# Weight quantising in three GpSimd passes, one late weighing per segment, and a new order of the tail

**Profile.** One profiled execution on the slowest core, in us unless ns is written; L12 is line 12 of the kernel. 1 busy time (PEld: TensorE's weight loads), 2 busy tenths in 40 slices (PEclk: granted clock), 3 DMA queues, 4 the chain that ended last, 5 costly groups with the idle time before them and its releaser, 6 DMA issues.

```text
span 337.1 us, 6159 instructions; the slowest of 8 cores (331.4 to 337.1 us)
## 1 busy us (share of the span) xinstructions
PE 286.4 (85%) x2251; PEld 126.5 (38%) x2258; DVE 266.4 (79%) x415; ACT 250.2 (74%) x460; POOL 84.8 (25%) x140
## 2 busy tenths in 40 slices
PE   4698899999988988988999979999929996495985
PEld 4287555332332332332332333433302542142642
DVE  4671789789899879888988866899991388999791
ACT  3376465789979889889989955678836799998352
POOL 6756100110013224210000013420540059062210
PEclk9999999999999999999999987999996999698799
DMA  3996572561002242345413401000000000000001
GB/s 105 151 174 180 183 156 53 132 158 55 14 16 88 79 135 87 86 134 148 137 41 126 146 6 33 1 4 0 4 0 2 0 1 0 2 0 0 32 33 62
DMA packets 14998, 23.31 MB, mean 69 GB/s; under 512 B 3352, under 2 KB 10360, under 8 KB 14584
## 3 DMA queue, kind: packets, MB, share of 16 engines
q0 software_dynamic: 3728, 14.94, 17.2%
q1 hardware_dynamic: 11240, 7.97, 8.8%
HBM read 19.50 MB, written 3.34 MB: 68 GB/s over the span
## 4 chain that ended last, share of the span: by engine, by line
PE 43%; DVE 22%; ACT 14%; issue 11%; DMA 5%; POOL 4%; ACTq 0%; SPq 0%; DVEq 0%; POOLq 0%
PE banks L1109 14%; PE banks L1077 13%; ACT probs L854 6%; DVE unit_max L696 5%; PE banks L949 4%; DMA attn<-in_W,idx 3%; PE banks L1093 3%; PE banks L992 2%; DVE work L1502 2%; DVE f_ymx L1508 2%; PE banks L1588 2%; DVE work L1494 2%; DVE w2q L749 2%; PE banks L1580 1%; PE banks L1119 1%
## 5 line engine op out<-in xcount | busy, mean ns | idle before, releaser
L696 DVE TENSOR_REDUCE unit_max<-banks 128x1 f32<-128x1024 f32 x128 | 150.0, 1218 | 13.2 <-PE banks L1077 12.7
L854 ACT ACTIVATE probs<-banks 128x512 f32<-128x512 f32 x256 | 137.7, 602 | 29.8 <-PE banks L1093 28.2
L1109 PE MATMUL banks<-probs,v 128*32 128x256 f32 x1024 | 84.2, 402 | 8.9 <-ACT o L860 8.8
L1093 PE MATMUL banks<-q,k 50*128 50x512 f16 x256 | 80.4, 393 | 12.4 <-DVE attn L719 5.9
L1077 PE MATMUL banks<-k,q 48*128 48x512 f16 x256 | 78.4, 385 | 1.0 <-DVE unit_max L696 0.7
L1109 PEld LDWEIGHTS banks<-probs,v 128*32 128x32 f32 x1024 | 21.0, 109 | 56.7 <-ACT probs L854 33.4
L581 POOL TENSOR_SCALAR work<-work,w_scale 128x1024 f32<-128x1024 f32 x16 | 17.8, 1116 | 69.7 <-PE banks L1093 69.7
L1077 PEld LDWEIGHTS banks<-k,q 48*128 48x128 f16 x256 | 14.5, 94 | 44.8 <-issue 24.8
L1093 PEld LDWEIGHTS banks<-q,k 50*128 50x128 f16 x256 | 17.9, 93 | 28.6 <-ACT probs L854 14.4
L1347 PE MATMUL banks<-w1q,xq_t 128*128 128x512 bf16 x62 | 16.3, 416 | 5.1 <-ACT xq_t L1361 5.0
L949 PE MATMUL banks<-x_own_t,wq_sb 128*128 128x128 f32 x128 | 17.8, 282 | 0.0
(11 more groups left out here) (181 smaller groups left out, 410.0 us busy)
## 6 DMA issues: line engine op xcount, KB each, us to landing
work<-in_w1t POOLq DMA_DIRECT2D x8, 512.0 KB, 6.0
work<-in_w2t POOLq DMA_DIRECT2D x8, 512.0 KB, 4.9
q_dram<-w2q SPq DMA_DIRECT2D x24, 64.0 KB
q<-q_dram SPq DMA_DIRECT2D x14, 96.0 KB
k<-k_dram SPq DMA_DIRECT2D x4, 288.0 KB, 6.3
wo_sb<-in_wo POOLq DMA_DIRECT2D x1, 1024.0 KB, 7.8
b_sb<-in_b POOLq DMA_DIRECT2D x1, 1024.0 KB, 5.9
ln_g_sb<-in_ln_g POOLq DMA_DIRECT2D x1, 1024.0 KB, 8.3
```

The costliest lines, as they stand in the source:

```text
L696: dve.tensor_reduce(unit_max[:, s % 2, c:c + 1], banks[:, bank:bank + 2, :], AXY, ALU.max).then_inc(S.s1_read, 1)
L854: act.activation(probs[:, k % SLOTS, x], score_bank(use_at["item", k, x]), ACT.Exp).then_inc(S.exp, 1)
L1093: pe.matmul(score_bank(use), k6[rows, g, kt * P:(kt + 1) * P], q6[rows, half, g * TILE_HEADS:(g + 1) * TILE_HEADS, :], start=True, stop=Tr ...
L1109: last = pe.matmul(banks[j * VW:(j + 1) * VW, PV_BANK, 0:HQ], v[:, kt, g, :], probs[:, k % SLOTS, x, jt, :], start=(kt == 0), stop=(kt == ...
```

**Timings so far.**

| | before |
|---|---|
| three runs | 341.85 us median (341.68 to 345.37) |
| profiled execution | 338.87 us, span of the slowest core 337.1 us |
| spans of the 8 cores | 331.4 to 337.1 us |
| TensorE busy | 286.4 us (85%) |
| VectorE busy | 266.4 us (79%) |
| ScalarE busy | 250.2 us (74%) |
| GpSimd busy | 84.8 us (25%) |

**Reference program.**

```python
W_eff = W.at[token_indices].add(delta); h = W_eff[x]           # 4 x 1024 tokens, 512 wide
# attention: layernorm, 32 query heads of 16, 8 key heads, softmax over 1024 keys
h = h + attention(layernorm(h), Wq, Wk, Wv) @ Wo
# feed-forward, inner width 2048
def weight_quant(w):
    scale = 1.0 / clip(mean(abs(w)), 1e-05)
    return clip(round(w * scale), -1.0, 1.0) / scale
def bitlinear158(x, w, b):
    return act_quant(rms_norm(x)) @ weight_quant(w).T + b
g = gelu(silu(bitlinear158(layernorm(h), w1, b1)))
h = h + bitlinear158(layer_norm(g, ln_g, ln_b), w2, b2)
```

**Patch.** GpSimd now rounds, subtracts with an upper clip, and applies the lower clip, for both weights: three passes for each of the 16 pieces, one pass per tick in five of each eight ticks. The sums of the second weight start at tick 31 in place of 60. The first tile of every segment but the first is weighed half a tick later (behind the first half of the following tick), and the outputs are turned and normalised one tick later. VectorE reads a mean in the tick of its product in place of the one behind it. The early stages of the feed-forward part stand at other ticks, three of the eight half products "u" now run in the loop, and the four lists of the tail have a new order (those of VectorE and GpSimd are left out below).

```diff
--- before.py
+++ after.py
@@ -67,7 +67,7 @@
 PV_LAG = 2
 SLOTS = 2 * PV_LAG
 OUTPUTS_AT = PV_LAG
-TURN_AT = OUTPUTS_AT
+TURN_AT = OUTPUTS_AT + 1
 NORMALISE_AT = TURN_AT + 1
 DRAIN = NORMALISE_AT + 2
@@ -77,12 +77,10 @@
 W1_ORDER, W1_EARLY = (4, 5, 6, 7, 0, 1, 2, 3), 4
 W1_LOAD_AT, W1_LOAD_STEPS = 2, 3
 LATER_AT = 62
-SLACK_STEPS = (4, 7)
-W1_ABS_STEPS = [-11, -8, -5, -2, 7, 12, 15, 20]
-W2_ABS_AT = 60
+ABS_STEPS = [[-11, -8, -5, -2, 7, 11, 14, 18], [31, 37, 43, 49, 55, 61, 67, 73]]
 MEAN_AT = 3
-CLIP_SLACK, CLIP_FIRST, ROUND_EARLY = (1, 5), 29, 3
-ROUND_FIRST, ROUND_SLACK = 93, (2, 5, 6, 7)
+QUANTISE_SLACK, QUANTISE_PASSES = (4, 5, 7, 0, 1), 3
 class Names:
@@ -117,19 +115,17 @@
     return 2 * k + x if k >= ALONE_AT else 2 * (k // 2 * 2 + 1 - x) + k % 2
-def piece_steps(first, slack):
-    return [k for k in range(first, STEPS) if k % TB in slack][:W_CHUNKS]
 def weights_at(k, steps):
     return [(w, at.index(k)) for w, at in enumerate(steps) if k in at]
-ABS_STEPS = [W1_ABS_STEPS, piece_steps(W2_ABS_AT, SLACK_STEPS)]
-CLIP_STEPS = [piece_steps(CLIP_FIRST, CLIP_SLACK), [STEPS - LEAD + c for c in range(W_CHUNKS)]]
-ROUND_STEPS = [[k - ROUND_EARLY for k in CLIP_STEPS[0]], piece_steps(ROUND_FIRST, ROUND_SLACK)]
+def quantise_steps(first):
+    return [k for k in range(first, STEPS) if k % TB in QUANTISE_SLACK][:W_CHUNKS * QUANTISE_PASSES]
+QUANTISE_STEPS = [quantise_steps(steps[-1] + MEAN_AT + 1) for steps in ABS_STEPS]
 def after_abs(k, late):
@@ -157,6 +153,14 @@
             at[(kind, which)] = len(uses)
             uses.append((kind, which))
     return uses, at
+def weighed_at(k):
+    tile = k - PV_LAG
+    late = 0 < tile - 1 < STEPS and (tile - 1) % TB == 0
+    return [tile - 1] if late else [], [tile] if 0 <= tile < STEPS and (tile == 0 or tile % TB) else []
 def outputs_at(k, at):
@@ -233,8 +237,7 @@
     S.abs_tot = sem("abs_totals_in_psum")
     S.abs_read = sem("abs_totals_read")
     S.mean = sem("mean_ready")
-    S.rounded = sem("weights_rounded")
-    S.clipped = [sem("w1_clipped"), sem("w2_clipped")]
+    S.clipped = [sem("w1_quantised"), sem("w2_quantised")]
     return S
@@ -562,6 +565,8 @@
             later = [(M.wo[:], rows_of(A.wo))] + [(dst[:], src.partition_broadcast(P)) for dst, src in (
                 (M.b1, A.b1), (M.ln_g, A.ln_g), (M.ln_b, A.ln_b), (M.b2, A.b2))]
+            ffn = pool_stages(pool)
             for k in range(-LEAD, STEPS):
                 later_piece, rest = divmod(k - W1_LOAD_AT, W1_LOAD_STEPS)
                 if rest == 0 and 0 <= later_piece < W_LOADS - W1_EARLY:
@@ -573,20 +578,26 @@
                     dst, src = later[(k - LATER_AT) // TB]
                     pool.wait_ge(S.s2, 2 * k)
                     pool.dma_start(dst, src).then_inc(S.wo_ld if dst is later[0][0] else S.late, 16)
-                for w, c in weights_at(k, ROUND_STEPS):
+                for w, i in weights_at(k, QUANTISE_STEPS):
+                    c, step = divmod(i, QUANTISE_PASSES)
+                    piece = W1_ORDER[c]
                     pool.wait_ge(S.mean, w + 1)
                     pool.wait_ge(S.s2, 2 * k)
-                    piece = W1_ORDER[c]
-                    pool.tensor_scalar(chunk[piece], chunk[piece], col(w_scale, w), ROUND, ALU.mult,
-                                       ALU.add).then_inc(S.rounded, 1)
-                for w, c in weights_at(k - 1, CLIP_STEPS):
-                    if w == 0:
-                        pool.wait_ge(S.clipped[0], c + 1)
-                        load_piece(1, W1_ORDER[c])
+                    if step == 0:
+                        link(pool.tensor_scalar(chunk[piece], chunk[piece], col(w_scale, w), ROUND, ALU.mult, ALU.add))
+                    elif step == 1:
+                        if w == 1 and c == W1_EARLY:
+                            for m in range(QM):
+                                for half in range(QH):
+                                    pool.wait_ge(S.q_st[m][half], 3 * 16)
+                        link(pool.tensor_scalar(quantised(w, piece), chunk[piece], ROUND, 1.0, ALU.subtract, ALU.min))
+                    else:
+                        pool.tensor_scalar(quantised(w, piece), quantised(w, piece), -1.0, None,
+                                           ALU.max).then_inc(S.clipped[w], 1)
+                        if w == 0:
+                            load_piece(1, piece)
             pool.wait_ge(S.late, 4 * 16)
-            ffn = pool_stages(pool)
             for kind, t in stages(FFN_POOL):
                 ffn[kind](t)
@@ -742,18 +753,11 @@
                     unit_maximum(k + LEAD)
                     if unit_of[k + LEAD][1] == UNITS - 1:
                         max_rows(unit_of[k + LEAD][0])
-                for w, c in weights_at(k, CLIP_STEPS):
-                    if w == 1:
-                        dve.wait_ge(S.rounded, W_CHUNKS + c + 1)
-                        piece = W1_ORDER[c]
-                        link(dve.tensor_scalar(quantised(w, piece), chunk[piece], ROUND, 1.0, ALU.subtract, ALU.min))
-                        dve.tensor_scalar(quantised(w, piece), quantised(w, piece), -1.0, None,
-                                          ALU.max).then_inc(S.clipped[1], 1)
                 for kind, t in stages(EARLY_VECTOR.get(k, "")):
                     if (kind, t) == ("scale_x2", 0):
                         dve.wait_ge(S.mean, 2)
                     ffn[kind](t)
-                for w in after_abs(k, MEAN_AT + 1):
+                for w in after_abs(k, MEAN_AT):
                     dve.wait_ge(S.abs_tot, w + 1)
                     dve.tensor_reduce(col(abs_tot, w), mean_bank(w), AX, ALU.add).then_inc(S.abs_read, 1)
                     dve.wait_ge(S.abs_read, w + 1)
@@ -761,6 +765,7 @@
                                            ALU.max))
                     link(dve.tensor_scalar(col(M.w_dq, w), col(w_mean, w), 1.0 / 127.0, None, ALU.mult))
                     dve.reciprocal(col(w_scale, w), col(w_mean, w)).then_inc(S.mean, 1)
+            dve.wait_ge(S.late, 4 * 16)
             for kind, t in stages(FFN_VECTOR):
                 ffn[kind](t)
@@ -880,12 +885,6 @@
                         {"query": high_part, "values": copy_v, "keys": place_next, "turned": copy_turned}[kind](which)
                 for kind, t in stages(EARLY_SCALAR.get(k, "")):
                     ffn[kind](t)
-                for w, c in weights_at(k, CLIP_STEPS):
-                    if w == 0:
-                        act.wait_ge(S.rounded, c + 1)
-                        act.activation(quantised(w, W1_ORDER[c]), chunk[W1_ORDER[c]], ACT.Sign,
-                                       bias=M.minus_round[:]).then_inc(S.clipped[0], 1)
                 for w, c in weights_at(k, ABS_STEPS):
                     piece = W1_ORDER[c]
                     act.wait_ge(S.ffn_w[w][piece], 16)
@@ -1129,15 +1128,15 @@
             for k in range(-LEAD, STEPS + DRAIN):
                 unit = k + LEAD if k + LEAD < len(unit_of) else None
-                weighed = k - PV_LAG if PV_LAG <= k < STEPS + PV_LAG else None
+                weighed = weighed_at(k)
                 items = tick_items(k) if 0 <= k < STEPS else [None, None]
                 for half in range(2):
                     if unit is not None:
                         unit_half(unit, half)
                     if items[half] is not None:
                         scores(*items[half])
-                if weighed is not None:
-                    weigh(weighed)
+                    for tile in weighed[half]:
+                        weigh(tile)
                 s = outputs_at(k, TURN_AT)
                 if s is not None:
                     turn(s)
@@ -1146,12 +1145,14 @@
                 if k == min(EARLY_TENSOR):
                     pe.wait_ge(S.s1_read, len(unit_of))
+                    pe.wait_ge(S.clipped[0], W_CHUNKS)
                 for kind, t in stages(EARLY_TENSOR.get(k, "")):
                     ffn[kind](t)
                 for kind, which in beside_at(k + LEAD):
                     beside(kind, which)
             pe.wait_ge(S.attn, len(SEGMENTS))
+            pe.wait_ge(S.clipped[1], W_CHUNKS)
             for kind, t in stages(FFN_TENSOR):
                 ffn[kind](t)
@@ -1243,35 +1244,33 @@
             "yt": (S.yq_t, 2 * t + n + 1), "f2": (S.f_o, t + 1)}[kind]
-EARLY_TENSOR = {STEPS + 1: "xt 0"}
-EARLY_SCALAR = {}
-EARLY_VECTOR = {STEPS - 13: "stats_h1 0, stats_h1 1",
-                STEPS - 12: "norm_x2 0",
-                STEPS - 11: "max_x2 0",
-                STEPS - 10: "scale_x2 0",
-                STEPS - 9: "norm_x2 1",
-                STEPS - 8: "max_x2 1",
-                STEPS - 7: "scale_x2 1",
-                STEPS - 5: "quantise_x2 0, quantise_x2 1"}
-FFN_TENSOR = ("xt 1, u 0, at 2, u 1, wo 2, at 3, u 2, u 3, wo 3, busy 0, xt 2, u 4, u 5, busy 1, xt 3, u 6, "
-              "u 7, busy 2, busy 3, yt 0, busy 4, busy 5, f2 0, yt 1, yt 2, f2 1, yt 3, f2 2, yt 4, f2 3, yt 5, f2 4, f2 5, yt 6, yt 7, f2 6, f2 7")
```

(33 more changed lines are left out.)

**Outcome.** New time over old: 1.021, so slower.

The changed kernel is slower: ratio 1.021 to the kernel before, 95% interval 1.012 to 1.030. In time its median is 350.2 us against 341.8 us (the ratio leaves out executions in which one die ran at a lower clock).

The account below looks back on a forecast made before the run. Up to 256 us VectorE, ScalarE and TensorE, nearly equal, set the ticks; mostly TensorE stalls go. Terms 5.9 + 2.5 + 4.5 + 4.5 + 2.5 + 2.5 = 22.4 us, taken as 19 for VectorE's floor: 323 us, between 315 and 333.

Parts of the forecast that it names:

- GpSimd does 48 passes in place of 16: GpSimd's passes over the weights: 48 for 16, at 1.11 us each, with no contention expected and no term in the sum.
- The stall of 5.9 us that was to go: TensorE's single wait for the normalised output, behind VectorE's 16 clip passes and early steps: nearly all 5.9 us should go.
- 2.5 us of slow clock: Behind that wait, some six slow weighing ticks (1.08 us against 0.64) at 0.4 us each should go, 2.5 us.
- The tail: Products start some 4 us earlier and fill VectorE's idle time; with more function table loads on ScalarE, 2.5 us gained.
- Means and late weighing: Means: matmul waits and a slow stretch go, 4.5 us. First weighing: half of 8.8 us waiting for copied output, 4.5 us.
- Sign passes off ScalarE: ScalarE loses eight sign passes of about 1 us; where it had slack they cost nothing, so 2.5 us gained.
- No contention: GpSimd's passes leave VectorE's 1.23 us row maximum alone; if they held VectorE off, 35.5 us back, near 358 us.

**Why the prediction failed.**

The prediction was a gain of about 19 us, to 323 us, and the kernel became 2.1% slower.

**Main cause.** The change gives GpSimd three passes over each of 16 pieces of weights, and two of the three are far longer than the prediction took. It knew one kind from the profile before (multiply and add, 1.11 us), took that length for the 32 new passes too, and put them at nothing in its sum. Subtract with minimum took 3.64 us and maximum 2.78 us, so a piece takes 7.54 us and not 3.4; GpSimd was busy for 187.3 us in place of 84.8. With those two passes replaced by a fill of 0.95 us and a pass of 0.37 us, and nothing else touched, the changed kernel went from 1.021 to 0.978 of the kernel before; with the clips put back on ScalarE and VectorE it went to 1.0005; and these passes alone, put into the kernel before, made it 1.9% slower. The failing step is "GpSimd does 48 passes in place of 16", priced from a row of another operation. The Trainium skill says in "GPSIMD Engine Reference", section 4.1 "Engine selection", that one-input elementwise work on GpSimd runs at roughly line rate. The rounding pass agrees, 1.12 us for 1024 columns; the minimum and maximum passes do not, and the measurement decides.

**Where the time went.** From the profiled execution of each kernel, in us, lowest and highest of its eight cores; a tick is counted from its first exponential:

| kernel | ticks 0 to 112 | ticks 112 to 127 | last exponential to last output normalised | from there to the end |
|---|---|---|---|---|
| before | 170.9 to 174.4 | 25.3 to 25.9 | 2.8 to 2.9 | 74.0 to 75.6 |
| changed | 163.6 to 174.8 | 28.1 to 35.0 | 7.9 | 71.0 to 71.6 |
| changed, the two GpSimd passes short | 160.3 to 160.9 | 25.9 to 26.6 | 7.9 | 71.0 to 75.5 |
| changed, clips back on ScalarE and VectorE | 166.5 to 168.8 | 27.1 to 28.1 | 7.9 | 71.0 to 71.7 |
| before, with the three passes alone | 169.4 to 180.5 | 25.4 to 26.0 | 2.8 to 3.0 | 74.0 to 75.4 |

Up to tick 112 the changed kernel is not the slower one: its even cores, which hardly wait for the row maxima's DMA, need 163.6 to 166.7 us there. Ticks 112 to 127 lose 8 to 10 us on most cores, and the new order of the tail another 2 us (5.1 us lost ahead of the last normalising on core 0, 2.8 us won behind it). Against the same kernel with short passes, even cores lose 3.1 to 6.0 us up to tick 112 and 8 to 9 us in the ticks behind it.

**How GpSimd's length reached the end.** It ends the second weight at 244.5 us on the slowest core. Behind that in its program stand the statistics that VectorE's early feed-forward steps need, and these stand ahead of the normalising of an output that frees a bank of TensorE's. TensorE waited 9.7 us there (13.9 us on most cores).

A second way goes through the row maxima, which pass through DRAM. In the profiled run the odd cores of the changed kernel, whose TensorE waited 3.3 to 7.1 us for them, were the slower ones, 341 to 346 us against 336 to 338 us. With the three passes alone in the kernel before, this was where most of the loss lay: three cores that waited 4.6 to 5.4 us had spans of 341.5 to 343.5 us, three that waited 0.5 us at most 329.9 to 332.1 us. With short passes the waits were at most 1.0 us. What makes this DMA late stays open. GpSimd also issues the bulk loads, and on core 0 two of 1 MB, 11.1 us apart before (152.4 and 163.5 us), went out at 159.5 and 160.8 us. But with the second pass writing f32, and the passes as long, they went out 0.8 us apart and no wait was over 1.8 us, with the kernel as slow (1.025); and with GpSimd's work as before and only the late weighing and the earlier means added, two cores waited 3.5 and 5.3 us all the same.

**The stall of 5.9 us that was to go.** The prediction took the clips out of VectorE's program and let the stall vanish with them, with 2.5 us of slow clock. It did not look at what came in their place: eight early steps gathered at tick 115, directly ahead of a normalising, with round trips to GpSimd between them. Even with GpSimd's passes short, 5.6 us of stall remained, and ticks 112 to 127 took 25.9 to 26.6 us against 25.3 to 25.9 us before: nothing of the 8.4 us showed. This step was wrong by itself, whatever GpSimd's speed. With the bundle of early steps two ticks later and GpSimd's passes long, that stall was gone, ticks 112 to 127 took 27.5 to 30.9 us, and the kernel was 1.0% over the kernel before, in place of 2.1%.

**The tail.** A gain of 2.5 us was forecast for products that start earlier. The new early steps and the new order of the tail are a loss instead, about 2.1% by the ratios (1 to 3% by their intervals): the changed kernel with its clips back stood at 1.0005, and the kernel before with only the late weighing and the earlier means, without that order, at 0.980. On core 0 of the changed kernel the last output was normalised 7.9 us after the start of the last exponential in place of 2.8, since three products and their dequantising came in between, and the tail behind it shortened only from 74.0 to 71.2 us. ScalarE's function table loads in the tail went from 8 to 10, at 1.28 us each. How the loss divides between the early bundle, the products and the rest of the order was not tried, and in the traces of core 0 its parts sum to 2 us, not to the 7 of the ratios.

**Means and late weighing.** The prediction gave 4.5 us to reading each mean in the tick of its product, and 4.5 us to weighing the first tile of a segment half a tick later. Alone in the kernel before, the two together gave 0.980, 6.8 us of 341.8 (3.7 to 9.9 by the interval). The waits for the copied output fell from 8.8 to 1.4 us and that for a mean was gone. Mechanism and size hold within the interval; how much each gives was not tried.

**Sign passes off ScalarE.** The prediction gave 2.5 us to the eight sign passes that ScalarE is rid of; they stood at ticks 29 to 57. Ticks 32 to 64 took 50.2 us before and 47.0 to 48.6 us with GpSimd's three passes alone; with the clips put back in the changed kernel they took 49.0 us, and with short GpSimd passes 45.2 us. So a gain of this size is there, and GpSimd's long passes take part of it back; the sums of the second weight moved into the same ticks, so it is not the sign passes alone that these numbers compare.

**No contention.** The prediction read from one overlap, a row maximum of 1.23 us under a GpSimd pass, that GpSimd does not hold VectorE off. That is true of the row maximum, at most 1.23 us in the kernel before, in the changed one and in that with short passes, and not of VectorE's small operations between SBUF tiles: one of 0.17 us took 2.55 us and ended with GpSimd's pass. Summed between 90 and 250 us, such stretching of two operations came to 6.9 us a core in the changed kernel. It was absent in the kernel before, where none of them fell under a GpSimd pass, and with short passes, where 8 of 192 did, so the short passes do not show how long a pass must be to stretch them. The Trainium skill, "SBUF — State Buffer", section "SBUF: two separate sides", says that the two engines share a port pair as an exclusive lock, held for the whole instruction, for VectorE's two-port modes and its operations with two SBUF inputs. The row maximum, which reads PSUM and was never held up, agrees with it, and so do the small operations that were. That the lock is held for the whole instruction is not what these traces show: 73 of the 121 that started under a pass took 0.17 to 0.19 us, and of the 66 stretched ones 25 ended with a pass and 41 about 1.07 us after one began, 1.7 to 2.6 us before its end. What this costs at the end was not isolated; up to tick 112 the even cores, which hardly wait for a DMA, are 3.1 to 6.0 us behind the kernel with short passes, and that bounds it there.

Put together as ratios, late weighing and earlier means 0.980, new order times 1.021 and GpSimd's passes times 1.021 make 1.021. Each factor is the quotient of two neighbouring kernels in one chain, so that they multiply to the result is no further test; that the passes alone, in the kernel before, gave 1.019 is one. Even with GpSimd passes of 2.4 us a piece the kernel came to 0.978, 334 us on the scale of the kernel before, just outside the range of 315 to 333 us.

**What to carry to other kernels.**

A duration on GpSimd belongs to its operation, not to its tile: price a new pass from a row with the same operation, or measure it alone before 48 of them are planned. When work leaves an engine's program in front of a wait, read what now stands in front of that wait, and which third engine it depends on, before the stall is booked as gone. Work pulled forward into a loop delays whatever stands behind it in program order; compare the end of the loop's last product with the start it buys.

**What the runs showed of the hardware.**

- GpSimd on 128x1024: multiply and add with a per-partition scale 1.12 us; subtract and minimum with constants 3.64 us, f32 or bf16 out; maximum with a constant 2.78 us, f32 or bf16 in; a bf16 fill 0.95 us. The maximum on 64 columns took 0.37 us, so about 2.5 ns a column. Whether the operation or the operands given as constants make the difference was not tried.
- VectorE's conversion of 128x8 elements between SBUF tiles takes 0.17 us. In the changed kernel it and the small operation behind it were stretched in 66 cases, to 2.55 us at most; 41 of these ended about 1.07 us after one of the two long GpSimd passes had begun, 25 with the end of a pass. VectorE's row maxima from PSUM took 1.23 us at most, with GpSimd passes over them or without.
- The clock can take back a gain later. With short GpSimd passes cores 0, 1, 6 and 7 needed 75.1 to 75.5 us from the last normalising to the end, core 0 at a mean granted clock of 0.79, and cores 2 to 5 of the same execution 71.0 to 71.6 us, core 3 at 0.91; in the changed kernel core 0 took 71.2 us at 0.90. What made it fall there stays open.
